# Norming the output rows of an attention kernel on VectorE in place of GpSimd

## The diff under test

In the loop of DVE the rows of batch w-2 are normed at r = 1 of window w, behind the inverse sum of that tile, for w from 2 to 15. The rows of batch 14 are normed behind the loop, ahead of the last `take_rows`; those of batch 15 were DVE's already. POOL keeps the inverse deviation and loses `finish_rows`. The store stays at r = 2.

```diff
+    NORM_AT = 1
...
                 if r == TOP_AT and w + 2 < B:
                     context_scale(w + 2, ps[:, JOB_BANK, :])
+                if r == NORM_AT and w >= 2:
+                    finish_rows(dve, w - 2)
                 if n == AX_AT:
                     parts_scale()
                 if n == MTOP_AT:
                     m_parts_scale()
+            finish_rows(dve, B - 2)
             take_rows(B - 1)
             finish_rows(dve, B - 1)
...
                 if w > 0:
                     inverse_deviation(w - 1)
-                    finish_rows(pool, w - 1)
             inverse_deviation(B - 1)
```

## The program it belongs to

```python
q = (x @ Wq + bq).reshape(b, ql, H, D_Q)          # 16 batches, ql = 100, H = 16, D_Q = 64
k = (ctx @ Wk + bk).reshape(b, kl, H, D_Q)        # kl = 1444
v = (ctx @ Wv + bv).reshape(b, kl, H, D_Q)
attn = softmax(einsum('bqhd,bkhd->bhqk', q, k) / sqrt(D_Q))
out = einsum('bhqk,bkhd->bqhd', attn, v).reshape(b, ql, H * D_Q) @ Wo + bo
x = x + out
mu = mean(x, -1); var = mean((x - mu) ** 2, -1)
return (x - mu) * rsqrt(var + 1e-5) * gamma + beta
```

## Where the time went without the edit

| | |
|---|---|
| profiled execution: time, span | 871.59 us, 869.8 us |
| PE busy | 846.3 us (97%) |
| DVE busy | 774.7 us (89%) |
| ACT busy | 779.6 us (90%) |
| POOL busy | 569.1 us (65%) |
| chain that ended last | PE 52%, ACT 14%, DVE 13%, DMA 8%, issue 7% |
| PE waited for the transposed high part | 9.0 us, 13 times, 1.8 us at most |
| DVE waited for ACT's exponentials (at L923) | 37.2 us, 85 times |
| DVE waited for PE's scores (at L917) | 18.3 us, 53 times |
| POOL waited for mean and variance (at L1266) | 122.3 us, 15 times |
| POOL L808, L811, L815, mean over 15 batches | 0.81, 1.50, 0.46 us (medians 808, 1497, 455 ns) |

### Profiler output for the unedited kernel

One profiled execution on the slowest core, in us unless ns is written; L12 is line 12 of the kernel. 1 busy time (PEld: TensorE's weight loads), 2 busy tenths in 40 slices (PEclk: granted clock), 3 DMA queues, 4 the chain that ended last, 5 costly groups with the idle time before them and its releaser, 6 DMA issues.

```text
span 869.8 us, 19632 instructions
## 1 busy us (share of the span) xinstructions
PE 846.3 (97%) x7306; PEld 605.2 (70%) x7306; DVE 774.7 (89%) x938; ACT 779.6 (90%) x1132; POOL 569.1 (65%) x575
## 2 busy tenths in 40 slices
PE   7999999999999999999999999999999999999996
PEld 6676776767677766777667776776767777677675
DVE  4988888999989989999899998999899999999984
ACT  5899999989999989999989999998989989999983
POOL 2283997949566693867749586694956669397301
PEclk9999999999999999999999999999999999999999
DMA  7899999999999999999999999999999999999985
GB/s 198 186 211 192 195 210 189 216 200 223 215 209 217 217 204 224 209 226 211 205 213 221 216 208 229 198 227 217 213 215 220 205 233 208 222 188 217 209 183 117
DMA packets 683939, 180.80 MB, mean 208 GB/s; under 512 B 654596, under 2 KB 683076, under 8 KB 683844
## 3 DMA queue, kind: packets, MB, share of 16 engines
q1 hardware_dynamic: 682372, 179.01, 105.7%
q10 hardware_dynamic: 1344, 0.53, 0.3%
q0 software_dynamic: 128, 0.01, 0.0%
HBM read 15.35 MB, written 0.82 MB: 19 GB/s over the span
## 4 chain that ended last, share of the span: by engine, by line
PE 52%; ACT 14%; DVE 13%; DMA 8%; issue 7%; SPq 4%; ACTq 0%; POOLq 0%; POOL 0%; DVEq 0%
PE ps L670 25%; PE ps L631 22%; DMA pt_hi<-p_hi 7%; DVE p_lo L932 6%; ACT p L1072 6%; ACT p_hi L1080 5%; DVE nmax L917 4%; SPq L429 2%; PE ps L495 2%; PE ps L488 2%; SPq L420 1%; ACT unused L1023 1%; DMA bq_pairs<-in_L_xattn_bq_dram 1%; DVE rsum L923 1%; ACT o_t L1110 1%
## 5 line engine op out<-in xcount | busy, mean ns | idle before, releaser
L932 DVE SCALAR_TENSOR_TENSOR p_lo<-p,rinv,p_hi 128x1444 f16<-128x1444 f32 x200 | 370.9, 1855 | 7.5 <-ACT p_hi L1080 7.0
L917 DVE TENSOR_REDUCE nmax<-ps 128x1 f32<-128x1446 f32 x200 | 330.0, 1650 | 18.8 <-PE ps L631 18.3
L1080 ACT ACTIVATE p_hi<-p,rinv 128x1444 f16<-128x1444 f32 x200 | 300.0, 1500 | 32.1 <-DVE rinv L925 28.5
L1072 ACT ACTIVATE p<-ps,nmax 128x1446 f32<-128x1446 f32 x200 | 292.2, 1461 | 17.8 <-DVE nmax L917 15.4
L670 PE MATMUL ps<-pt_hi,c_hi 128*128 128x256 f16 (+1 forms) x1232 | 252.9, 261 | 11.4 <-DMA pt_hi<-p_hi 9.0
L670 PE MATMUL ps<-pt_hi,c_lo 128*128 128x256 f16 (+1 forms) x1232 | 253.0, 261 | 0.0
L631 PE MATMUL ps<-ct_hi,g_hi 128*128 128x482 f16 (+3 forms) x624 | 155.5, 367 | 0.8 <-DVE g_lo L892 0.7
L631 PE MATMUL ps<-ct_lo,g_hi 128*128 128x482 f16 (+3 forms) x624 | 154.9, 366 | 0.0
L631 PE MATMUL ps<-ct_hi,g_lo 128*128 128x482 f16 (+3 forms) x624 | 154.9, 366 | 0.0
L670 PEld LDWEIGHTS ps<-pt_hi,c_hi 128*128 128x128 f16 x1232 | 114.1, 98 | 50.4 <-issue 16.8
L1204 POOL TENSOR_TENSOR g_raw<-g_raw,gb_b 128x400 f32<-128x400 f32 x60 | 81.0, 1350 | 96.2 <-ACT g_raw L1096 96.2
(11 more groups left out here) (138 smaller groups left out, 863.0 us busy)
## 6 DMA issues: line engine op xcount, KB each, us to landing
c_raw<-in_ctx_dram SPq DMA_DIRECT2D x32, 256.0 KB, 6.1
pt_hi<-p_hi SPq DMA_TRANSPOSE x200, 3.5
pt_lo<-p_lo SPq DMA_TRANSPOSE x200, 3.7
c_raw<-in_ctx_dram SPq DMA_DIRECT2D x16, 192.0 KB
c_raw<-in_ctx_dram SPq DMA_DIRECT2D x48, 18.0 KB
out_dram<-late_sb SPq DMA_DIRECT2D x16, 50.0 KB
x_sb<-in_x_dram SPq DMA_DIRECT2D x1, 600.0 KB
o_t<-in_L_xattn_Wq_dram SPq DMA_DIRECT2D x2, 256.0 KB, 4.5
```

The source lines that it names most:

```text
L917: dve.tensor_reduce(nmax[:, n % RING:n % RING + 1], ps[:, bank:bank + 3, 0:KEYW], AX.XY, ALU.max, negate=True).then_inc(s_nm, 1)
L932: dve.scalar_tensor_tensor(out=p_lo[:, n % LOS, 0:KL], in0=p32[:, n % P32S, 0:KL], scalar=rinv[:, i:i + 1], in1=p_hi[:, par, 0:KL], op0=AL ...
L1072: act.activation(p32[:, n % P32S, :].rearrange("p (k w) -> p k w", w=KEYW), ps[:, bank:bank + 3, 0:KEYW], ACT.Exp, bias=nmax[:, i:i + 1], ...
L1080: act.activation(p_hi[:, par, 0:KL], p32[:, n % P32S, 0:KL], ACT.Copy, scale=rinv[:, i:i + 1]).then_inc(s_hi, 1)
```

## Measured

The kernel now needs 0.6% more time.

The changed kernel takes 876.08 us (median of 11 runs, 874.62 to 879.77), the kernel before 871.86 us beside it (11 runs, 867.11 to 874.1): ratio 1.006, 95% interval 1.004 to 1.008. The ratio makes it 5.2 us more; the two medians lie 4.2 us apart. It is slower, by little but by more than the interval.

The account below looks back on a forecast made before the run. The prediction took TensorE as the fullest engine (107.68 of 110 us), with VectorE and ScalarE pacing long softmax stretches. It added 2 us of delay reaching TensorE to 872.95 us, giving 875.0 us, between 871.5 and 880.0.

Parts of the forecast that it names:

- Nothing won on GpSimd: Norm taken off GpSimd, about 2.8 us for each of 15 batches: off the path, so no gain.
- Three operations of 0.93 us on VectorE: Norm in VectorE's loop: 0.347, 0.293 and 0.291 us, 0.93 us for each of 14 batches, 13 us in all.
- VectorE behind the scores, and catching up: Row maximum after the norm: already 0.57 us late, catching up 0.5 us a tile, needing two to three tiles more.
- 0.1 to 0.3 us of each 0.93 in ten windows, 2 us in all: Softmax stretches from about r = 3: share of VectorE's delay reaching TensorE, 1 to 3 us in some ten windows.
- the lean to slower: Whole kernel: chance 0.45 of slower by over 0.2%, 0.42 of within 0.2%, 0.13 of faster.
- The rival way: VectorE's idle time absorbs 0.93 us before r = 3, low part unstretched: about 871.5 us; faster by over 0.2%, chance 0.13.

## Afterwards

### Why the prediction was nearly right, and where it fell short

**The outcome and its main cause.** The change makes the kernel 0.6% slower (ratio 1.004 to 1.008, 5.2 us by the ratio; medians 876.08 and 871.86 us). The cause is time that VectorE spends in the softmax loop. In the second tile (r = 1) of each batch's stretch of 12 or 13 tiles the norm holds VectorE up for 1.44 us. Of this 0.91 us are its three operations' own; the other 0.53 us come from a collision: GpSimd begins to add the bias to the next queries in the middle of the norm, and the norm's last operation takes 0.82 us instead of 0.29. With that add made to wait until the norm was through, and everything else as in the change, the kernel took 870.67 us against 869.45 before (ratio 1.0012, 0.9992 to 1.0032). With the norm taken off GpSimd and given to no engine, nothing was lost (0.9999). How the loss divides between the norm's own time and the collision is not shown: the wait also made the low parts of the probabilities in the next tiles shorter, and with the norm one tile earlier, where its last operation met no collision, the kernel still took 874.36 us against 869.45 (ratio 1.0048).

**Nothing won on GpSimd: right.** The prediction held that taking the norm off GpSimd gives nothing, as GpSimd waits in front of it and behind it. With it taken off and given to no engine, the ratio was 0.9999 (0.9977 to 1.002).

**Three operations of 0.93 us on VectorE: the step that failed.** The term was sized from the last batch's norm, which runs when GpSimd has nothing to do. In the loop the three took 1.44 us (0.33, 0.29, 0.82). The operations to look at were GpSimd's: in the trace before, its query add starts in this very tile, 0.08 us behind ScalarE's release and 0.42 us behind the end of VectorE's inverse sum, where the norm was to go. That trace also had the warning the other way round: GpSimd's subtraction took 2.35 us there against 0.94, because it ran into VectorE's low part. The Trainium skill, SBUF — State Buffer, section Who interferes with whom, says that a VectorE instruction with two SBUF inputs contends with a GpSimd instruction that reads SBUF, and that the order of issue decides which of them blocks. This trace agrees: an addition of 100 x 128 took 0.82 us behind GpSimd's add, 0.29 us when it came first.

**VectorE behind the scores, and catching up: right in kind.** The prediction had VectorE behind the scores at this point, catching up by some 0.5 us a tile, and a remainder reaching TensorE in the softmax stretches. Row maxima came 1.81 us behind the scores in the tile after the norm (0.32 before), and caught up by about 0.5 us a tile to 0.18 three tiles later. In the stretch of the chain that was followed, TensorE met the delay at the transposed high part, not at the scores. The way as a whole is not shown: its waits for the high part were 9.0 us before the change and 10.4 us with it, a difference of 1.4 us where 5.2 were lost.

**0.1 to 0.3 us of each 0.93 in ten windows, 2 us in all: too small.** Measured 5.2 us in 14 windows, 0.37 us each. Part of the failing is the size of the hold-up, part the share of it that gets through. The prediction also counted VectorE's low parts as fixed, but GpSimd's work stretches them by more or less as the timing shifts. Norm and low parts of the four tiles from the norm on together took 0.31 us more for each window than before with GpSimd's add held (ratio 1.0012), 0.47 us with only the first of the three operations (1.0011), 0.71 us with the norm one tile earlier (1.0048), 1.30 us with the change (1.006, and 1.0082 the second time) and 2.40 us with the held add and one more operation of 0.68 us on VectorE (1.0158). These are single executions of each kernel; they suggest that the first 0.3 to 0.5 us is nearly free and that 0.3 to 0.4 of a larger hold-up reaches the end.

**The predicted time.** 875.0 us in a range of 871.5 to 880.0 held 876.08, as the lean to slower did; part of that is luck, for the collision was not in the sum, the sum came out at less than half of 5.2 us, and it started from 872.95 us, where the kernel before took 871.86 in more runs.

**The rival way, faster because GpSimd would no longer stretch the low part: didn't happen.** The low part's mean went from 1855 to 1848 ns only. Of the 77 low parts above 1.75 us in the trace before, none began under one of GpSimd's three norm operations; most began under its splitting of queries, results and context, which stayed.

**Open.** With the norm one tile earlier VectorE was further behind the scores when it came (1.13 us on average before any change, against 0.72 us at r = 1). Whether that, or the longer low parts behind it, makes it dearer than the norm with GpSimd's add held (874.36 against 870.67 us, at nearly the same busy time of VectorE, 783.8 and 782.9 us) was not taken apart. Nor was the kernel before run with its query add held: the hold may be worth something without the norm.

### What to carry to other kernels

Before moving an operation to another engine, put the timelines of the two engines that collide on top of each other at the new place: a duration read where the other engine is idle is a lower bound. Ask which of the two will start first, and if it is the one with time to spare, try to make it wait: a single semaphore wait on GpSimd gave back most of the loss here, by freeing the norm's last operation and by shortening the low parts behind it. After such an edit add up all that the collisions stretch, not only the one that you aimed at: the operation of 0.68 us that was added to the kernel with the wait came with 1.4 us of longer low parts. VectorE with 10% idle time took up a hold-up of 0.3 to 0.5 us in each 52 without a loss that could be measured; it didn't take up 1.3 us.

### What the runs showed of the hardware

Collisions between VectorE and GpSimd are decided by which starts first, and the loser may lose more than its own length. GpSimd's subtraction (128 x 400) took 0.94 us alone and 2.35 us when it began 0.17 us after VectorE's low part (1.71 us, unhurt). When the subtraction began 0.42 us ahead it kept its 0.94 us and the low part took 2.04 us; behind a GpSimd cast of 0.52 us that had begun 0.10 us ahead, the low part took 1.93 us. The row maximum, which reads the score banks, stayed at 1.65 us under the same additions of GpSimd. The same three operations of the norm thus took 1.44 or 0.91 us by a shift of 0.6 us in GpSimd's start (0.50 against 1.13 us behind the start of the norm in window 5, counted from 0).

VectorE's busy time in the whole program is no measure of the loss. It grew by 8.2 us (774.7 to 782.9) for a loss that can't be told from zero and by 9.1 us (to 783.8) for 4.2 us, for the busy time counts the low parts, which the hold had shortened, along with the norm. It grew by 15.1 us for 5.2 us, and by 29.4 us (to 804.1) for 13.7 us (1.58% of 868.79).
